# Out products of eight gated experts in three f32r passes, with split inputs, and one of them issued later

## The chip, the cores and the metric

One core of a Trainium2 chip. The metric is the device time of one execution of the whole program, in microseconds (us); lower is better. Engines: PE is TensorE, DVE is VectorE, ACT is ScalarE, POOL is GpSimd, SP is SyncE, which issues the DMAs. 2048 tokens of width 128 pass through two layers of attention and experts.

## The reference, cut to what matters

The change is in the last stage, the experts of the second layer. The reference sorts the tokens by expert; the kernel computes the same sum over all eight experts with a gate that is zero for the six that a token did not choose.

```python
def _L1_ffn_ref(inputs, gate_kernel, w0, w1, wo):
    E = 8; TOPK = 2; D = 128; F = 512
    gate_logits = jnp.einsum('bsd,de->bse', inputs, gate_kernel)
    weights, selected_experts = jax.lax.top_k(gate_logits, TOPK)
    weights = jax.nn.softmax(weights.astype(jnp.float32), axis=-1).astype(dtype)
    ...
    layer_1 = _gmm(sorted_hidden, w0, onehot)
    layer_2 = _gmm(sorted_hidden, w1, onehot)
    intermediate = jax.nn.silu(layer_1) * layer_2
    layer_3 = _gmm(intermediate, wo, onehot)
    unsort = jnp.take(layer_3, jnp.argsort(sort_idx), axis=0)
    combined = unsort * jnp.ravel(weights)[:, None]
    out = jnp.sum(combined.reshape(-1, TOPK, D), axis=1)
...
x = x + gb * _L1_ffn_ref(h, L1_ffn_gate_kernel, L1_ffn_w0, L1_ffn_w1, L1_ffn_wo)
```

## The kernel before

Everything lies transposed, features on the 128 partitions and tokens along the free dimension. `swiglu_experts` (L1179) runs a loop over pairs of experts, `Fori` over three rounds and a fourth written out (`experts`, L1208). In a round, u = 0 is the even and u = 1 the odd expert; each works through four blocks of 512 tokens (b, QB = 512), and each block through four units (f), one for every 128 of the 512 hidden features. The five engines run this order each for itself and meet at semaphores.

One unit on PE (`hidden_products`, L1258) is a product with w0 into `a_ps` and one with w1 into `b_ps`. The input of the second is the block's source times its gate, made by POOL (`gated`, L1242). Each product is three passes (`product`, L1252): the f32 operands are split into a high part, rounded to the short format f32r, and a low part, the rest; high x high, high x low and low x high are added up in PSUM. ACT makes the high parts with a copy (`weights_high` L1291, `gated_high_part` L1295) and DVE the low parts with a subtraction (`weights_low` L1323, `gated_low_part` L1327). ACT then applies silu to `a_ps` (L1307), and DVE multiplies it with `b_ps` into `hidden` (L1343). `a_ps` and `b_ps` have two buffers each: a unit's product waits for the silu, or the multiplication, of the unit two before it.

`out_products` (L1266) multiplies a block's four hidden tiles with wo and adds them to `o_ps`, which holds the sum over experts for all four blocks. It uses f32 operands as they are; PE runs such a product as two instructions. It is issued one block late, after the units of the next block, but after an expert's last block it follows at once, so that two stand together there.

SP loads an expert's w0, w1, gates (spread over the partitions) and wo (`load`, L1216 to L1220) into one of two sets of buffers. A set is reloaded when the out products of its expert are done (L1228 and L1229, waiting on `s_o`). ACT and DVE split the next expert's weights in the second block of the expert that runs (`f == 2 and b == 1`, L1311 and L1346); ACT waits there for all four DMAs of that load.

Of the kernel before, what the change touches and what calls it, by code (L numbers as in the profile page):

```python
# [12 lines left out]
F32 = mybir.dt.float32  # L13
BF16 = mybir.dt.bfloat16
F32R = mybir.dt.float32r
U32 = mybir.dt.uint32
ALU = mybir.AluOpType
ACT = mybir.ActivationFunctionType
# [24 lines left out]
P = 128; S = 2048; H = 16; HD = 8  # L43
QB = 512
NT = S//P
NB = S // QB
# [22 lines left out]
UNITS = [(n, c, t) for n, c in CHUNKS for t in range(4*c+4)]  # L69
# [323 lines left out]
D = P  # L393
# [785 lines left out]
def swiglu_experts(nc, tag, c, src, rows, rows_dram, w0, w1, wo, gain, x):  # L1179
# [5 lines left out]
    F = 4  # L1185
    with ExitStack() as ctx:  # L1186
        sb = lambda n, s, d=F32: ctx.enter_context(nc.sbuf_tensor(tag + n, s, d))
        sem = c.semaphores.of(tag)
        ps = lambda n, s: ctx.enter_context(nc.psum_tensor(tag + n, s, F32))
        w_sb = sb("w_sb", [P, 2, 2, F * P]); wo_sb = sb("wo_sb", [P, 2, F, D])  # L1190
        w_high = sb("w_high", [P, 2, 2, F * P], F32R); w_low = sb("w_low", [P, 2, 2, F * P], F32R)
        src_high = sb("src_high", [P, S], F32R); src_low = sb("src_low", [P, S], F32R)
        gates = sb("gates", [P, 2, S]); gated = sb("gated", [P, 2, QB])
        gated_high = sb("gated_high", [P, 2, QB], F32R); gated_low = sb("gated_low", [P, 2, QB], F32R)
# [4 lines left out]
        s_w_high = sem("w_high_ready"); s_w_low = sem("w_low_ready")  # L1199
        s_gated = sem("src_gated"); s_g_high = sem("gated_high_ready"); s_g_low = sem("gated_low_ready")  # L1200
        s_a = sem("a_ready"); s_b = sem("b_ready"); s_silu = sem("silu_ready"); s_hidden = sem("hidden_ready")
        s_o = sem("o_ready"); s_x = sem("x_ready")
        UNITS = NB * F

        AHEAD = 2
        block = ctx.enter_context(nc.Block())

        def experts(engine, body):  # L1208

            with engine.Fori(0, E // 2 - 1) as it: body(it, False)  # L1210
            body(E // 2 - 1, True)
# [18 lines left out]
        @block.gpsimd  # L1230
        def _(pool):
            pool.memset(zeros[:, :], 0.0).then_inc(s_zero, 1)

            def body(it, last):
                for u in range(2):
                    for b in range(NB):
                        cols = slice(b * QB, (b + 1) * QB)
                        n = it * 2 * NB + (u * NB + b)
                        if b == 0: pool.wait_ge(s_load[u], it * 64 + 64)

                        pool.wait_ge(s_g_low, n + (AHEAD - 1))
                        pool.tensor_tensor(gated[:, b % 2, :], src[:, cols], gates[:, u, cols], ALU.mult).then_inc(s_gated, 1)  # L1242
            experts(pool, body)

        @block.tensor
        def _(pe):
            pe.wait_ge(s_zero, 1)
            for b in range(NB):
                pe.matmul(o_ps[:, b, :], zeros[:, 0:P], zeros[:, :], start=True, stop=True)
            pe.wait_ge(s_src_low, NB)  # L1250

            def product(dst, w, high, low):  # L1252

                pe.matmul(dst, w_high[w], high, start=True, stop=False)  # L1254
                pe.matmul(dst, w_high[w], low, start=False, stop=False)  # L1255
                return pe.matmul(dst, w_low[w], high, start=False, stop=True)  # L1256

            def hidden_products(u, b, f, U):  # L1258

                cols, mine = slice(b * QB, (b + 1) * QB), slice(f * P, (f + 1) * P)  # L1260
                pe.wait_ge(s_silu, U + (AHEAD - 1))
                product(a_ps[:, f % 2, :], (slice(None), u, 0, mine), src_high[:, cols], src_low[:, cols]).then_inc(s_a, 1)
                pe.wait_ge(s_hidden, U + (AHEAD - 1))
                product(b_ps[:, f % 2, :], (slice(None), u, 1, mine), gated_high[:, b % 2, :], gated_low[:, b % 2, :]).then_inc(s_b, 1)

            def out_products(u, b, n):  # L1266
                pe.wait_ge(s_hidden, n * F + (F + AHEAD))
                for f in range(F):
                    mm = pe.matmul(o_ps[:, b, :], wo_sb[:, u, f, :], hidden[:, b % 2 * F + f, :], start=False, stop=True, skip_group_check=True)  # L1269
                mm.then_inc(s_o, 1)  # L1270

            def body(it, last):
                for u in range(2):
                    pe.wait_ge(s_load[u], it * 64 + 64)
                    pe.wait_ge(s_w_low, it * 4 + 2 * (u + 1))
                    for b in range(NB):
                        n = it * 2 * NB + (u * NB + b)
                        pe.wait_ge(s_g_low, n + (1 + AHEAD))
                        for f in range(F): hidden_products(u, b, f, n * F + f)
                        if b: out_products(u, b - 1, n - 1)  # L1280
                    out_products(u, NB - 1, n)
            experts(pe, body)

        @block.scalar
        def _(act):
            act.sem_inc(s_silu, AHEAD)

            def weights_high(u, loads):
                act.wait_ge(s_load[u], loads)
                for w in range(2):  # L1290
                    act.activation(w_high[:, u, w, :], w_sb[:, u, w, :], ACT.Copy).then_inc(s_w_high, 1)  # L1291

            def gated_high_part(n, parity):
                act.wait_ge(s_gated, n + 1)
                act.activation(gated_high[:, parity, :], gated[:, parity, :], ACT.Copy).then_inc(s_g_high, 1)  # L1295

            for b in range(NB):
                act.activation(src_high[:, b * QB:(b + 1) * QB], src[:, b * QB:(b + 1) * QB], ACT.Copy).then_inc(s_src_high, 1)
            weights_high(0, 64)
            gated_high_part(0, 0)  # L1300

            def body(it, last):
                for k in range(2 * UNITS):
                    u, b, f = k // UNITS, k // F % NB, k % F
                    act.wait_ge(s_a, it * 2 * UNITS + (k + 1))

                    act.activation(silu[:, k % 4, :], a_ps[:, k % 2, :], ACT.Silu).then_inc(s_silu, 1)  # L1307
                    ends = last and u == 1

                    if f == 1 and not (ends and b == NB - 1): gated_high_part(it * 2 * NB + (u * NB + b + 1), (b + 1) % 2)  # L1310
                    if f == 2 and b == 1 and not ends: weights_high(1 - u, it * 64 + 64 * (u + 1))  # L1311
            experts(act, body)

        @block.vector
        def _(dve):
            dve.sem_inc(s_hidden, AHEAD)
            dve.sem_inc(s_g_low, AHEAD)

            def weights_low(u, n):

                for w in range(2):
                    dve.wait_ge(s_w_high, n + (w + 1))
                    dve.tensor_tensor(w_low[:, u, w, :], w_sb[:, u, w, :], w_high[:, u, w, :].bitcast(F32), ALU.subtract).then_inc(s_w_low, 1)  # L1323

            def gated_low_part(n, parity):
                dve.wait_ge(s_g_high, n + 1)
                dve.tensor_tensor(gated_low[:, parity, :], gated[:, parity, :], gated_high[:, parity, :].bitcast(F32), ALU.subtract).then_inc(s_g_low, 1)  # L1327

            for b in range(NB):
                cols = slice(b * QB, (b + 1) * QB)  # L1330
                dve.wait_ge(s_src_high, b + 1)
                dve.tensor_tensor(src_low[:, cols], src[:, cols], src_high[:, cols].bitcast(F32), ALU.subtract).then_inc(s_src_low, 1)
            weights_low(0, 0)
            gated_low_part(0, 0)

            def body(it, last):
                for k in range(2 * UNITS):
                    u, b, f = k // UNITS, k // F % NB, k % F
                    U = it * 2 * UNITS + k
                    dve.wait_ge(s_silu, U + (1 + AHEAD))  # L1340

                    dve.wait_ge(s_b, U + 1)
                    dve.tensor_tensor(hidden[:, b % 2 * F + f, :], silu[:, k % 4, :], b_ps[:, k % 2, :], ALU.mult).then_inc(s_hidden, 1)  # L1343
                    ends = last and u == 1
                    if f == 1 and not (ends and b == NB - 1): gated_low_part(it * 2 * NB + (u * NB + b + 1), (b + 1) % 2)
                    if f == 2 and b == 1 and not ends: weights_low(1 - u, it * 4 + 2 * (u + 1))  # L1346
            experts(dve, body)
            dve.wait_ge(s_o, E * NB)
            for b in range(NB):
                cols = slice(b * QB, (b + 1) * QB)  # L1350
                dve.scalar_tensor_tensor(out=x[:, cols], in0=o_ps[:, b, :], scalar=gain, in1=x[:, cols],  # L1351
                                         op0=ALU.mult, op1=ALU.add).then_inc(s_x, 1)
# [301 lines left out]
```

## Time and profile before

| | us |
|---|---|
| median of 3 runs | 2244.93 |
| lowest and highest of them | 2236.66 and 2254.56 |
| the profiled execution | 2248.31 |
| its span, first to last instruction | 2246.5 |

The rows in the section further on come from the profiled execution. Times are us from the span's start unless ns is said. An instruction's duration runs to its modelled or recorded end, and the next one on the same engine can start somewhat before that. The granted clock is TensorE's, as a share of 2.4 GHz. In brackets at the end of a row of the timeline stands how long the engine had been idle and what ended that.

### The profile page before, as it was taken

To read this page: it belongs to the slowest core of one execution; us is meant where nothing else is said; L and a number is where in the kernel's file an instruction comes from. 1 tells how busy PE (TensorE), PEld (TensorE's weight loads), DVE (VectorE), ACT (ScalarE), POOL (GpSimd) and SP (SyncE) were. 2 spreads that over 40 slices of the span, in tenths; PEclk is the share of its full clock that TensorE was granted. 3 is DMA by queue.
4 is the path that set the end of the run, shared out by engine and by line. 5 is a ranking of instruction groups with operands and counts; after the bars stand their busy time and mean duration, and the time that the engine had idled before them with its cause. 6 is when DMAs were issued, how large, how long until landed. Compare 5 with 4: busy or idle time off the path is not lost. (4 is left out here: it accounts for less than half of the span.)

```text
span 2246.5 us, 32170 instructions
## 1 busy us (share of the span) xinstructions
PE 1960.8 (87%) x11916; PEld 992.8 (44%) x11918; DVE 1397.3 (62%) x2930; ACT 1016.3 (45%) x1617; POOL 107.5 (5%) x206
## 2 busy tenths in 40 slices
PE   6498899998977796999999798489999998599998
PEld 3233333334333434777773333223333335466665
DVE  3498888982772476565567534588888972444343
ACT  2356676773432342434430223256666773333332
POOL 0100000001000000000000000100000001111110
PEclk9689999997987798999999698689999996799999
DMA  2601111001001003000000000611111001102110
GB/s 83 169 15 46 51 43 39 21 25 57 0 0 44 0 26 106 1 1 1 1 1 0 1 0 1 173 29 40 43 39 39 25 31 46 67 33 66 39 59 19
DMA packets 48176, 83.28 MB, mean 37 GB/s; under 512 B 9184, under 2 KB 26392, under 8 KB 46616
## 3 DMA queue, kind: packets, MB, share of 16 engines
q1 hardware_dynamic: 48032, 81.36, 12.1%
q8 instruction: 90, 1.47, 0.3%
q14 instruction: 54, 0.44, 0.1%
HBM read 46.41 MB, written 34.67 MB: 36 GB/s over the span
## 5 line engine op out<-in xcount | busy, mean ns | idle before, releaser
L263 DVE TENSOR_REDUCE att_pmax<-att_p 128x1 f32<-128x512 f32 (+3 forms) x1280 | 697.6, 604 | 139.8 <-PE att_p L319 95.9
L297 ACT ACTIVATE att_probs<-att_s 128x1024 f32<-128x1024 f32 (+3 forms) x640 | 539.5, 898 | 313.5 <-PE att_s L332 214.3
L316 PE MATMUL att_p<-att_kb,att_qb 64*128 64x512 bf16 (+3 forms) x1280 | 362.2, 380 | 70.7 <-DMA att_qb<-in_q_const 47.5
L332 PE MATMUL att_s<-att_qb,att_kb 64*128 64x512 bf16 (+3 forms) x1280 | 290.7, 374 | 35.0 <-DMA att_qb<-att_turned 31.6
L351 PE MATMUL att_acc<-att_probs,vb 128*9 128x512 f32 (+3 forms) x2560 | 312.1, 541 | 0.0
L316 PEld LDWEIGHTS att_p<-att_kb,att_qb 64*128 64x128 bf16 x1280 | 100.7, 95 | 367.7 <-DVE att_pmax L263 314.2
L1343 DVE TENSOR_TENSOR exp_hidden<-exp_silu,exp_b_ps 128x512 f32<-128x512 f32 x128 | 88.0, 687 | 161.4 <-PE exp_b_ps L1256 159.4
L1058 ACT ACTIVATE moa_probs<-moa_s_ps,moa_negmax 128x512 f32<-128x512 f32 x128 | 87.9, 698 | 201.9 <-DVE moa_negmax L1028 201.9
L1307 ACT ACTIVATE exp_silu<-exp_a_ps 128x512 f32<-128x512 f32 x128 | 76.5, 597 | 177.0 <-PE exp_a_ps L1256 177.0
L999 PE MATMUL moa_acc<-moa_turned,values 128*128 128x128 f32 x1024 | 143.6, 284 | 4.8 <-DVE moa_turned L1018 3.0
L977 PE MATMUL moa_s_ps<-keys,queries 128*128 128x512 f32 (+3 forms) x352 | 127.4, 487 | 14.7 <-PEq L870 12.9
L999 PEld LDWEIGHTS moa_acc<-moa_turned,values 128*128 128x128 f32 x1024 | 125.3, 193 | 31.3 <-DVE moa_turned L1018 25.5
L319 PE MATMUL att_p<-consts_bf 64*128 64x128 bf16 x1024 | 132.1, 230 | 0.0
L332 PEld LDWEIGHTS att_s<-att_qb,att_kb 64*128 64x128 bf16 x1280 | 86.7, 96 | 75.3 <-DMA att_qb<-att_turned 34.5
L1269 PE MATMUL exp_o_ps<-exp_hidden,exp_wo_sb 128*128 128x512 f32 x256 | 113.7, 592 | 0.0
L319 PEld LDWEIGHTS att_p<-consts_bf 64*128 64x128 bf16 x1024 | 87.9, 101 | 26.6 <-issue 7.7
L336 PE MATMUL att_s<-consts_bf 64*128 64x128 bf16 x1024 | 95.8, 219 | 0.0
L475 ACT ACTIVATE ln_squares<-ln_centred 128x512 f32<-128x512 f32 x36 | 22.5, 626 | 142.9 <-DVE ln_centred L451 142.9
L1026 DVE TENSOR_REDUCE moa_pmax<-moa_s_ps 128x1 f32<-128x512 f32 x128 | 82.1, 682 | 5.2 <-PE moa_s_ps L981 3.0
L1034 DVE TENSOR_REDUCE moa_total<-moa_sums 128x1 f32<-128x4 f32 x32 | 5.0, 157 | 121.5 <-ACT moa_probs L1058 121.5
L336 PEld LDWEIGHTS att_s<-consts_bf 64*128 64x128 bf16 x1024 | 68.9, 95 | 20.0 <-issue 0.9
L977 PEld LDWEIGHTS moa_s_ps<-keys,queries 128*128 128x128 f32 x352 | 57.5, 195 | 40.5 <-issue 29.7
(219 smaller groups left out, 2639.1 us busy)
## 6 DMA issues: line engine op xcount, KB each, us to landing
o_parts<-att_o_sb SPq DMA_DIRECT2D x64, 256.0 KB, 2.4
exp_gates<-gate_rows SPq DMA_DIRECT2D x8, 1024.0 KB, 6.0
att_kb<-k_rows SPq DMA_DIRECT2D x32, 192.0 KB, 3.6
att_qb<-q_rows SPq DMA_DIRECT2D x32, 192.0 KB, 3.7
att_strips<-o_parts SPq DMA_DIRECT2D x16, 256.0 KB, 3.1
band<-near_band SPq DMA_DIRECT2D x8, 512.0 KB, 4.2
exp_w_sb<-in_L_ffn_w SPq DMA_DIRECT2D x16, 256.0 KB, 2.8
q_rows<-qkv_part_h SPq DMA_DIRECT2D x6, 512.0 KB, 4.7
```

The lines of the kernel that those rows point to most:

```text
L263: dve.tensor_reduce(pmax[:, k%2, h, i-4*b, k0//QB:k0//QB+1], p1[:, bank, 0:w], AX.X, ALU.max).then_inc(s_free, 1)
L297: act.activation(probs[:, x%N_PROBS, :, 0:w], s2[:, x%2, :, 0:w], ACT.Exp).then_inc(s_exp, 1)
L316: mm = pe.matmul(p1[:, bank, 0:w], qb[head(h), u, i*P:(i+1)*P], kb[head(h), u, k0:k0+w], start=True, stop=True)
L319: mm = pe.matmul(p1[:, bank, w-P:w], c.ident_halves[head(h), part, :], c.mask_q[head(h), part, :], start=False, stop=True, skip_group_chec ...
L332: mm = pe.matmul(s2[:, e%2, h, 0:w], kb[head(h), u, t*P:(t+1)*P], qb[head(h), u, b*QB+f:(b+1)*QB], start=True, stop=True)
L336: mm = pe.matmul(s2[:, e%2, h, 0:P], c.ident_halves[head(h), part, :], c.mask_k[head(h), part, :], start=False, stop=True, skip_group_chec ...
L351: mm = pe.matmul(acc[strip:strip+HD+1, f:QB], vb[:, 2*n+h, t, :], probs[:, e%N_PROBS, h, 0:w], start=(t == 0 or (t == 1 and b > 0)), stop= ...
L977: mm = pe.matmul(s_ps[:, k, a - k0:z - k0], q, keys[:, which, a:z], start=(a == k0), stop=True, skip_group_check=True)
L999: mm = pe.matmul(acc[:, i % 2, 0:P], values[:, 4 * k + j, :], turned[:, k, j * P:(j + 1) * P], start=(k == 0 and j == 0), stop=(k == C - 1 ...
L1058: act.activation(probs[:, i % 2, k * QB:(k + 1) * QB], s_ps[:, k, :], ACT.Exp, bias=negmax[:, i % 2:i % 2 + 1], accum_out=sums[:, i % 2, k ...
L1269: mm = pe.matmul(o_ps[:, b, :], wo_sb[:, u, f, :], hidden[:, b % 2 * F + f, :], start=False, stop=True, skip_group_check=True)
L1343: dve.tensor_tensor(hidden[:, b % 2 * F + f, :], silu[:, k % 4, :], b_ps[:, k % 2, :], ALU.mult).then_inc(s_hidden, 1)
```

## The change

The out products' operands are split as well: wo into `wo_high` (a third ACT copy in `weights_high`) and `wo_low` (a third DVE subtraction in `weights_low`), and each hidden tile into `hidden_high`, copied by ACT after the silu of the next unit, and `hidden_low`, subtracted by POOL. An out product is then three passes of f32r operands for each hidden tile, and PE waits for each tile's low part. POOL's gating moves ahead: the one of the next block stands before the four subtractions of the block. DVE's multiplication waits, before it overwrites a hidden tile, for POOL's subtraction of the tile eight units earlier. The even expert's last out product is issued after the units of the odd expert's first block; the odd expert's stands at the end of the round, as before.

```diff
+        wo_high = sb("wo_high", [P, 2, F, D], F32R); wo_low = sb("wo_low", [P, 2, F, D], F32R)
+        hidden_high = sb("hidden_high", [P, 2 * F, QB], F32R); hidden_low = sb("hidden_low", [P, 2 * F, QB], F32R)
...
@@ gpsimd
+            pool.sem_inc(s_h_low, 2 * F)
+            def gate(n, u, b, loads):
+                cols = slice(b * QB, (b + 1) * QB)
+                if b == 0: pool.wait_ge(s_load[u], loads)
+                pool.wait_ge(s_g_low, n + (AHEAD - 1))
+                pool.tensor_tensor(gated[:, b % 2, :], src[:, cols], gates[:, u, cols], ALU.mult).then_inc(s_gated, 1)
+            def hidden_low_part(U, slot):
+                pool.wait_ge(s_h_high, U + 1)
+                pool.tensor_tensor(hidden_low[:, slot, :], hidden[:, slot, :], hidden_high[:, slot, :].bitcast(F32), ALU.subtract).then_inc(s_h_low, 1)
+            gate(0, 0, 0, 64)
...
-                        if b == 0: pool.wait_ge(s_load[u], it * 64 + 64)
-                        pool.wait_ge(s_g_low, n + (AHEAD - 1))
-                        pool.tensor_tensor(gated[:, b % 2, :], src[:, cols], gates[:, u, cols], ALU.mult).then_inc(s_gated, 1)
+                        if not (last and u == 1 and b == NB - 1):
+                            if b < NB - 1: gate(n + 1, u, b + 1, 0)
+                            else: gate(n + 1, 1 - u, 0, it * 64 + 64 * (u + 1))
+                        for f in range(F): hidden_low_part(n * F + f, b % 2 * F + f)
@@ tensor
             def out_products(u, b, n):
-                pe.wait_ge(s_hidden, n * F + (F + AHEAD))
                 for f in range(F):
-                    mm = pe.matmul(o_ps[:, b, :], wo_sb[:, u, f, :], hidden[:, b % 2 * F + f, :], start=False, stop=True, skip_group_check=True)
+                    slot = b % 2 * F + f
+                    pe.wait_ge(s_h_low, n * F + (2 * F + f + 1))
+                    pe.matmul(o_ps[:, b, :], wo_high[:, u, f, :], hidden_high[:, slot, :], start=False, stop=False, skip_group_check=True)
+                    pe.matmul(o_ps[:, b, :], wo_high[:, u, f, :], hidden_low[:, slot, :], start=False, stop=False, skip_group_check=True)
+                    mm = pe.matmul(o_ps[:, b, :], wo_low[:, u, f, :], hidden_high[:, slot, :], start=False, stop=True, skip_group_check=True)
                 mm.then_inc(s_o, 1)
...
-                    pe.wait_ge(s_w_low, it * 4 + 2 * (u + 1))
+                    pe.wait_ge(s_w_low, it * 6 + 3 * (u + 1))
...
                         if b: out_products(u, b - 1, n - 1)
-                    out_products(u, NB - 1, n)
+                        elif u: out_products(0, NB - 1, n - 1)
+                out_products(1, NB - 1, n)
@@ scalar
+                act.activation(wo_high[:, u, :, :], wo_sb[:, u, :, :], ACT.Copy).then_inc(s_w_high, 1)
+            def hidden_high_part(U, slot):
+                act.wait_ge(s_hidden, U + (1 + AHEAD))
+                act.activation(hidden_high[:, slot, :], hidden[:, slot, :], ACT.Copy).then_inc(s_h_high, 1)
...
                     if f == 2 and b == 1 and not ends: weights_high(1 - u, it * 64 + 64 * (u + 1))
+                    if k: hidden_high_part(it * 2 * UNITS + (k - 1), (k - 1) % (2 * F))
+                hidden_high_part(it * 2 * UNITS + (2 * UNITS - 1), (2 * UNITS - 1) % (2 * F))
@@ vector
+                dve.wait_ge(s_w_high, n + 3)
+                dve.tensor_tensor(wo_low[:, u, :, :], wo_sb[:, u, :, :], wo_high[:, u, :, :].bitcast(F32), ALU.subtract).then_inc(s_w_low, 1)
...
+                    dve.wait_ge(s_h_low, U + 1)
                     dve.tensor_tensor(hidden[:, b % 2 * F + f, :], silu[:, k % 4, :], b_ps[:, k % 2, :], ALU.mult).then_inc(s_hidden, 1)
...
-                    if f == 2 and b == 1 and not ends: weights_low(1 - u, it * 4 + 2 * (u + 1))
+                    if f == 2 and b == 1 and not ends: weights_low(1 - u, it * 6 + 3 * (u + 1))
```

## Rows read from the trace of the kernel before

**Rows 1.** The page: span; busy time of each engine (share), instructions.

```profile
span 2246.5 us, 32170 instructions
PE 1960.8 (87%) x11916; PEld 992.8 (44%) x11918; DVE 1397.3 (62%) x2930; ACT 1016.3 (45%) x1617; POOL 107.5 (5%) x206
```

**Rows 2.** Stretches: from:to, length, busy per engine, granted clock, DMA share, GB/s.

```profile
2021.80:2057.30 35.50, 35.50 (x129) 24.09 (x128) 15.16 (x22) 12.69 (x22) 5.16 (x4) 1.00 0.16 52
```

**Rows 3.** Chain that ended last, by time: start, length, engine, output, line.

```profile
1955.97 0.43 PE exp_b_ps L1256
...
1982.64 6.87 PE exp_o_ps L1269 x16
...
2003.84 0.23 PE exp_a_ps L1254
...
2009.29 3.43 PE exp_o_ps L1269 x8
2012.72 0.23 PE exp_a_ps L1254
```

**Rows 4.** Timeline of one unit, and the next unit's multiplication: start, length, instruction.

```profile
1957.90 0.40 PE L1254 MATMUL exp_a_ps<-exp_src_high,exp_w_high 128*128 128x512 f32 x1
...
1958.79 0.60 ACT L1307 ACTIVATE exp_silu<-exp_a_ps 128x512 f32<-128x512 f32 x1 [0.79 <-PE exp_a_ps L1256]
...
1959.54 0.69 DVE L1343 TENSOR_TENSOR exp_hidden<-exp_silu,exp_b_ps 128x512 f32<-128x512 f32 x1 [0.68 <-PE exp_b_ps L1256]
...
1960.90 0.69 DVE L1343 TENSOR_TENSOR exp_hidden<-exp_silu,exp_b_ps 128x512 f32<-128x512 f32 x1 [0.67 <-PE exp_b_ps L1256]
```

**Rows 5.** Tile exp_gated, and line 551: count, ns min/median/max, first and last start.

```profile
L1242 POOL TENSOR_TENSOR exp_gated<-h,exp_gates x32: 1266/1296/1708, 1946.7 to 2206.9; 128x512 f32<-128x512 f32 x32
L1295 ACT ACTIVATE exp_gated_high<-exp_gated x32: 622/623/630, 1948.0 to 2219.6; 128x512 fp32r<-128x512 f32 x32
L1327 DVE TENSOR_TENSOR exp_gated_low<-exp_gated,exp_gated_high x32: 678/684/686, 1950.1 to 2220.5; 128x512 fp32r<-128x512 f32 x32
...
L551 POOL TENSOR_TENSOR qkv_part_l<-qkv_rest,qkv_part_m x16: 1151/1154/1159, 59.7 to 1416.3; 128x512 bf16<-128x512 f32 x16
```

**Rows 6.** Timeline of ACT around the weights' copies, second block of the first odd expert.

```profile
1998.40 0.60 ACT L1307 ACTIVATE exp_silu<-exp_a_ps 128x512 f32<-128x512 f32 x1 [0.24 <-PE exp_a_ps L1256]
1999.67 1.15 ACT L1291 ACTIVATE exp_w_high<-exp_w_sb 128x512 fp32r<-128x512 f32 x2 [0.67 <-DMA exp_wo_sb<-in_L_ffn_wo]
```

**Rows 7.** DMA issues: tiles, count, size, median us to landing; timeline of SP.

```profile
exp_wo_sb<-in_L_ffn_wo SPq DMA_DIRECT2D x8, 256.0 KB, 8.2
...
1991.15 0.39 SPq L1220 DMA_DIRECT2D exp_wo_sb<-in_L_ffn_wo  x1
```

**Rows 8.** Timelines of POOL and DVE where they overlap, and the stage's first pass.

```profile
1946.70 1.27 POOL L1242 TENSOR_TENSOR exp_gated<-h,exp_gates 128x512 f32<-128x512 f32 x1 [11.83 <-DMA exp_wo_sb<-in_L_ffn_wo]
1947.21 1.31 DVE L1323 TENSOR_TENSOR exp_w_low<-exp_w_sb,exp_w_high 128x512 fp32r<-128x512 f32 x1 [9.61 <-ACT exp_w_high L1291]
1947.92 1.71 POOL L1242 TENSOR_TENSOR exp_gated<-h,exp_gates 128x512 f32<-128x512 f32 x1
...
1950.92 0.79 PE L1254 MATMUL exp_a_ps<-exp_src_high,exp_w_high 128*128 128x512 f32 x1 [12.29 <-DVE exp_gated_low L1327]
...
2008.04 0.69 DVE L1343 TENSOR_TENSOR exp_hidden<-exp_silu,exp_b_ps 128x512 f32<-128x512 f32 x1
2008.05 1.30 POOL L1242 TENSOR_TENSOR exp_gated<-h,exp_gates 128x512 f32<-128x512 f32 x1 [6.95 <-DVE exp_gated_low L1327]
```

**Rows 9.** Stretches around two gaps of PE in other stages; columns as in rows 2.

```profile
777.80:780.10 2.30, 0.03 (x1) 0.00 (x0) 1.65 (x4) 0.00 (x0) 0.00 (x0) 1.00 0.00 0
780.20:783.50 3.30, 3.29 (x9) 0.93 (x10) 1.28 (x2) 1.25 (x2) 0.00 (x0) 1.00 0.00 0
...
1373.30:1376.60 3.30, 3.30 (x4) 1.11 (x4) 0.69 (x1) 0.53 (x1) 0.00 (x0) 0.50 0.01 2
```

**Rows 10.** Timeline of PE: the first matmul after the second of these gaps.

```profile
1373.27 3.61 PE L428 MATMUL ln_mean_ps<-x,consts 128*128 128x512 f32 x4 [2.84 <-PEq L38]
```

More of the change, by code:

```diff
@@ L1201, in swiglu_experts @@
         s_a = sem("a_ready"); s_b = sem("b_ready"); s_silu = sem("silu_ready"); s_hidden = sem("hidden_ready")
-        s_o = sem("o_ready"); s_x = sem("x_ready")
+        s_h_high = sem("hidden_high_ready"); s_h_low = sem("hidden_low_ready"); s_o = sem("o_ready"); s_x = sem("x_ready")
         UNITS = NB * F
@@ L1236, in body @@
                     for b in range(NB):
-                        cols = slice(b * QB, (b + 1) * QB)
                         n = it * 2 * NB + (u * NB + b)
-                        if b == 0: pool.wait_ge(s_load[u], it * 64 + 64)
-                        pool.wait_ge(s_g_low, n + (AHEAD - 1))
-                        pool.tensor_tensor(gated[:, b % 2, :], src[:, cols], gates[:, u, cols], ALU.mult).then_inc(s_gated, 1)
+                        if not (last and u == 1 and b == NB - 1):
+                            if b < NB - 1: gate(n + 1, u, b + 1, 0)
+                            else: gate(n + 1, 1 - u, 0, it * 64 + 64 * (u + 1))
+                        for f in range(F): hidden_low_part(n * F + f, b % 2 * F + f)
             experts(pool, body)
```

## The prediction

> **What bounds the kernel now.** I read the page first, then the last stage alone. The page gives one core whose TensorE is busy 87% of a span of 2246.5 us; the profiled execution took 2248.31 us, so 1.8 us lie around the span, and it stands 3.4 us above the median of the runs (2244.93) [rows 1]. The change touches only the last stage, which fills 1945 to 2246, so every other stage is left alone, and the question is what bounds this one. The view by stretches (35.5 us for one expert) shows TensorE busy 35.50 of 35.50 us at granted clock 1.00, with DVE at 15.2, ACT at 12.7 and POOL at 5.2 us [rows 2]. So TensorE sets the pace without a gap, and the other engines have room. The chain of waits says what it spends its time on: four units of six short passes (0.23 us each), then eight passes of the out product in 3.43 us, which is 0.429 each; the first pass of a block comes every 8.88 us, and where two out products stand together they take 6.87 [rows 3].
>
> **Part 1, the out products.** Each block loses 8 passes (3.43) and gets 12 of the form that the hidden products have now: same 128x128 weights and 512 columns, in the format f32r. Those come one every 1.36 / 6 = 0.227 us, since multiplications on DVE start 1.36 us apart, one per unit [rows 4]. So a block costs 12 x 0.227 = 2.72 instead of 3.43, 0.71 less, and 32 blocks give **-22.7 us**. That is also the ceiling: nothing else is removed.
>
> **Part 2, the splits beside it.** Added are 128 copies on ACT (0.623 by the row of the same form), 128 subtractions on POOL (1.296 by the row of its product, same shape), and per expert one more copy and one more subtraction (0.623 and 0.68) [rows 5]. None runs on TensorE; what hides them is the block of 5.44 + 2.72 = 8.16 us, if the chain through them is shorter. I count from the first pass of a block n. From [rows 4], silu of a unit starts 0.89 and ends 1.49 after its first pass, and hidden is written 2.33 after it. ACT and DVE start the next instruction about 0.53 and 0.60 after the one before (two copies take 1.15) [rows 6]. Then:
> - ACT: silu 0 ends 1.49; copy of the last hidden of block n-1 to 2.1. POOL: its subtraction 2.15 to 3.45, then the gating of block n+1, which is now queued behind it, to 4.75.
> - ACT waits in its order for that gating: gated copy 4.8 to 5.4, copy of hidden 0 to 6.0, silu 2 to 6.6, copy 1 to 7.2, silu 3 to 7.8, copy 2 to 8.5. DVE: gated_low to 6.1, hidden 2 to 7.4, hidden 3 to 8.6.
> - POOL: subtractions 0 to 2 from 6.1 to 10.0, and the last one at 8.16 + 2.15, as in the round before.
>
> What TensorE needs from this: gated_low at 8.16 (6.1), hidden 2 at 8.85 (7.4), silu 3 at 9.53 (7.8), hidden 3 at 10.2 (8.6), and for the out product at 13.6 a last subtraction at 11.6. All are ahead by 1.5 us or more, so in a steady block the splits cost nothing. The tightest thing is POOL's own round, five operations and 1.35 us in which it waits for two copies on ACT: 5 x 1.28 + 1.35 = 7.75 of 8.16. The wait of DVE's multiplication for the subtraction two blocks back is met long before. The price of POOL's subtraction is not shown with an f32r output: its rows at this shape span 1.15 (a subtraction to bf16) to 1.71 [rows 5, 8]; I take 1.296, the row nearest in form.
>
> **Part 3, out product of the last block issued later.** The out product of an even expert's last block now stands after the four units of the next expert's first block. SP waits for it before it issues the load of the expert after next, four DMAs. Today the pair of out products ends at 1989.51, and ACT can copy the new weights at 1999.67, after 0.67 us of waiting for the DMA: 10.2 us later [rows 3, 6]. The last of the four DMAs is issued at 1991.15, and eight such land in a median of 8.2 us [rows 7], which makes 9.8. I take 9.9 from the release to ACT's copy. ACT reaches this copy after silu 2 of the second block, 9.5 us after the load was released (1998.40 + 0.60) [rows 6]. That cover goes: the load is released at the first pass of the odd expert's second block, and ACT is there by 6.6. It waits until 9.9, and silu 3 is queued behind it. Three weight copies (3 x 0.53) start copy 1 at 11.5, silu 3 runs 12.0 to 12.6, and TensorE, which wants silu 3 at 9.53, stands until about 12.65: **3.1 us** (3.0 to 3.4 by the two ends of the landing). This comes in three loop rounds, since the last loads nothing: **+9.3**.
>
> For the loads of odd experts the release stays at the end of a round, 5.44 us ahead of the second block, so they have landed at 4.5 when ACT comes by 6.6. Here the third copy counts: silu 3 ends at 9.3, 0.25 us in time, and hidden 3, behind three subtractions on DVE, 0.15 in time. I take 0; if one of them is held up as the 1.31 us one is [rows 8], it is some 0.6 in each of four, 2.5 in all.
>
> **Part 4, the end of a round.** The odd expert's last out product must follow at once. Counted from that block's first pass, its out products are due at 8.16, 8.84, 9.5 and 10.2, and the subtractions end at 7.4, 8.7, 9.9 and 11.2: it ends at 11.9 instead of 10.9, **1.1 us** in three rounds, **+3.3**. In the last round no gating precedes them and the last ends at 8.7, so it costs nothing.
>
> **Part 5, the clock.** Stalls of 3 us are new to this stage. Elsewhere in the trace a gap of 2.84 us in dense work is followed by 3.3 us at granted clock 0.50; after a gap of 2.3 us it stayed at 1.00 [rows 9, 10]. At 0.50 (1.2 instead of 2.4 GHz) this stage's passes take 0.43 instead of 0.23 [rows 3], so 3.3 us lose 3.3 x (1 - 0.227 / 0.43) = 1.6. I take that for each of the three stalls, **+4.8** (bounds: none, and two such stretches in a row, 9.4). The end of a round has gaps below 0.8 us; I take 0, with 4.8 as the other end if each is followed by such a stretch.
>
> **Part 6, the start.** One more copy and subtraction stand ahead of the first pass, which now waits for the chain of weight copies, subtractions and gated_low (the first subtraction starts at 1947.21, the first pass at 1950.92) [rows 8]. The subtraction adds **+0.6**.
>
> **Sum.** -22.7 + 9.3 + 3.3 + 4.8 + 0.6 = -4.7: the profiled execution goes from 2248.3 to 2243.6, and the median from 2244.9 to **2240.2**.
>
> **Rivals.**
> - *The gain lands.* The landing does not stall TensorE and the clock stays up, because the load is quicker or ACT arrives later than I count. Against it: in today's order ACT already comes 0.67 us too early at one of these loads [rows 6], and it cannot pass it. -22.7 + 3.3 + 0.6 = -18.8: 2226.
> - *POOL becomes the bound* (the other side). Place: its round of five operations and 1.35 us. My sum breaks even when a block costs 8.16 + 4.7 / 32 = 8.31, that is at 1.39 us an operation. At the 1.71 of [rows 8] a block takes 9.9, 1.0 more than today's 8.88, and 32 of them give +33: 2278, with the other stalls hidden in it. For it: 0.1 us of slack in an operation. Against it: of 32 products on POOL one took 1.71 and the median is 1.296 [rows 5].
> - *DVE holds POOL up once a block.* In [rows 8] DVE's subtraction (two SBUF inputs) starts beside one POOL product and takes 1.31 us, and the next product, of which it covers the beginning, takes 1.71. DVE's multiplication has one input in PSUM; it began at 2008.04 beside a POOL product of 2008.05 and took 0.69 against 1.30, so it is not held. Left is gated_low, once a block: 0.68 on POOL's round gives 8.43, 0.27 over 8.16, some 28 times +7.5 on my forecast: 2248. I have it almost past (it ends at 6.1, when POOL starts), so I give it little.
>  The Trainium skill, "GPSIMD Engine Reference", Specifications, says that POOL shares its SBUF interfaces with VectorE and contends with instructions that have two SBUF inputs; the trace agrees by 1.71 against 1.27. The same page, Engine selection, advises VectorE for such element-wise work, as about twice as fast; by that the 128 subtractions would be put on DVE, and the rows have 0.684 against 1.296.
> - *The passes don't get shorter*: 0.43 each as at the low clock, 12 x 0.43 = 5.16 a block, 32 x 1.73 = +55: 2300. Against it: the same form runs at 0.227 for 256 products.
>
> **How the numbers follow.** Forecast 0.55; gain lands 0.20; POOL the bound 0.12; DVE holds POOL 0.10; passes not shorter 0.03. The range reaches from the landed gain (2226) to a POOL operation of 1.5 us (a block of 8.85, no gain left, and losses of 18: 2263); what is outside is most of the 0.15 of the two worst and a little below. The forecast's own range, with 3.0 to 3.4 for the stalls, 0 to 9.4 for the clock and up to 7.3 for what I took as 0, is 2235 to 2253. A change of 1% (22 us) is about what a measurement of this kernel can tell from none, as its runs spread over 18 us. The ceiling of 22.7 makes faster by over 1% hardly possible: 0.04. Slower by over 1% needs POOL above 1.5 us or the long passes: 0.11. Within 1%: 0.85.
>
> **What would show it.** Right: out passes 0.227 apart; one gap of about 3 us on TensorE in the first units after a loop round's sixth block, three times, behind ACT's wait for the DMA of the weights, with granted clock 0.50 after it; a wait of about 1 us in the last out product of three rounds; other blocks of 8.2 us. Wrong: POOL's subtraction above 1.39, TensorE waiting for POOL in steady blocks, or no wait of ACT for the DMA.

## The result and the profile after

| | before | after |
|---|---|---|
| median of the comparison, us | 2249.74 (4 runs) | 2284.91 (4 runs) |
| lowest and highest, us | 2236.66 and 2291.16 | 2276.08 and 2296.28 |
| the profiled execution, us | 2248.31 | 2283.48 |

The ratio is 1.0179 [1.0103, 1.0255]; it leaves out the one execution of before at 2291.16, which was slow. Forecast was 2240.2, with a range of 2226 to 2263: the kernel measured slower, and outside the range. The profiled executions are 35.2 us apart.

**After A**, the page (busy time of each engine, and the granted clock in 40 slices of 57 us):

```profile
span 2281.7 us, 32888 instructions
PE 1987.9 (87%) x12044; PEld 1021.0 (45%) x12046; DVE 1400.7 (61%) x2938; ACT 1082.6 (47%) x1753; POOL 271.8 (12%) x334
PEclk8689999996987656999999979679999998799999
```

The page alone misleads. Against [rows 1] TensorE is busy 27.1 us longer with 128 more matmuls, and POOL 164 us longer; one would look for the loss in the changed stage. The clock row has a dip to 5 and 6 in its 14th to 16th slice, at 740 to 910 us. The changed stage lies behind 1990.

**After B**, stretches (from:to, length, busy of PE, PEld, DVE, ACT, POOL, granted clock, DMA share, GB/s): the stage at 785, the changed stage from its first pass to the start of DVE's last additions, one expert in it, and what follows two stalls:

```profile
785.00:800.00 15.00, 14.88 (x21) 3.21 (x22) 5.32 (x8) 3.44 (x5) 0.00 (x0) 0.51 0.00 0
800.00:878.00 78.00, 78.00 (x106) 16.55 (x106) 35.68 (x54) 17.86 (x26) 0.00 (x0) 0.50 0.00 0
1992.00:2273.40 281.40, 271.34 (x1152) 219.81 (x1152) 122.42 (x180) 168.10 (x310) 202.86 (x158) 0.97 0.12 40
2062.00:2097.00 35.00, 34.68 (x151) 27.86 (x150) 16.02 (x24) 22.59 (x42) 26.27 (x21) 1.00 0.15 53
2046.10:2051.60 5.50, 5.50 (x13) 4.34 (x14) 2.15 (x4) 2.85 (x6) 4.66 (x4) 0.50 0.00 0
2187.60:2191.60 4.00, 4.00 (x11) 3.09 (x12) 2.01 (x3) 1.92 (x4) 4.00 (x4) 0.57 0.00 0
```

The same two stages in before:

```profile
784.00:800.00 16.00, 16.00 (x42) 4.06 (x40) 13.49 (x21) 6.87 (x10) 0.00 (x0) 1.00 0.00 1
800.00:830.00 30.00, 30.00 (x77) 7.71 (x76) 25.22 (x39) 13.06 (x19) 0.00 (x0) 1.00 0.00 1
1950.90:2238.30 287.40, 287.32 (x1024) 194.68 (x1024) 118.79 (x174) 102.41 (x175) 38.77 (x30) 0.99 0.12 39
```

The changed stage became shorter: 281.4 instead of 287.4, 6.0 less. It starts 41.1 us later (1992.0 instead of 1950.9), and 41.1 - 6.0 = 35.1 is the difference of the two executions. So the loss lies ahead of the changed stage. It is in one that the change doesn't touch, the queries of the first layer's attention over experts: for every 512 columns a product in f32 with the queries' weights (L831) and two products over 32 rows that make masks (L834).

**After C**, the tiles (count, ns min/median/max, first and last start):

```profile
L831 PE MATMUL queries_q_ps<-normed,q_w x64: 1057/1061/1222, 785.1 to 877.9; 128*128 128x512 f32 x64
...
L1241 POOL TENSOR_TENSOR exp_gated<-h,exp_gates x32: 1271/1294/1712, 1987.2 to 2257.5; 128x512 f32<-128x512 f32 x32
...
L1245 POOL TENSOR_TENSOR exp_hidden_low<-exp_hidden,exp_hidden_high x128: 1278/1298/1852, 1998.0 to 2269.7; 128x512 fp32r<-128x512 f32 x128
```

The same products of the queries in before:

```profile
L831 PE MATMUL queries_q_ps<-normed,q_w x64: 592/630/697, 780.2 to 830.0; 128*128 128x512 f32 x64
```

The 64 products took 92.8 us from first to last start instead of 49.8: **43.0 us more**, at granted clock 0.50 throughout instead of 1.00 (1.2 and 2.4 GHz). TensorE counts as busy all along, so no idle time points at it. The queries began 4.9 us later in after, and what lies between them and the changed stage took 6.8 us less: 4.9 + 43.0 - 6.8 = 41.1.

**After D**, timeline (start, length, instruction; in brackets the idle time ahead and what ended it): PE at the entry to the queries, then ACT, SP and PE around the first stall of the changed stage, with the first pass of some blocks, and the two other stalls:

```profile
785.12 1.91 PE L831 MATMUL queries_q_ps<-normed,q_w 128*128 128x512 f32 x2 [2.38 <-PEq L1578]
786.97 1.03 PE L834 MATMUL queries_mask_ps<-moa_rows_bf,consts_bf 32*128 32x512 bf16 x2
787.92 2.08 PE L831 MATMUL queries_q_ps<-normed,q_w 128*128 128x512 f32 x2
...
2032.55 0.39 PE L1268 MATMUL exp_a_ps<-exp_src_high,exp_w_high 128*128 128x512 f32 x1
2032.90 0.36 SPq L1219 DMA_DIRECT2D exp_w_sb<-in_L_ffn_w  x1
2038.25 0.58 ACT L1330 ACTIVATE exp_silu<-exp_a_ps 128x512 f32<-128x512 f32 x1
2040.71 0.39 PE L1268 MATMUL exp_a_ps<-exp_src_high,exp_w_high 128*128 128x512 f32 x1
2043.34 1.15 ACT L1309 ACTIVATE exp_w_high<-exp_w_sb 128x512 fp32r<-128x512 f32 x2 [4.51 <-DMA exp_wo_sb<-in_L_ffn_wo]
2044.40 0.61 ACT L1310 ACTIVATE exp_wo_high<-exp_wo_sb 128x512 fp32r<-128x512 f32 x1
2044.92 0.61 ACT L1314 ACTIVATE exp_hidden_high<-exp_hidden 128x512 fp32r<-128x512 f32 x1
2045.44 0.57 ACT L1330 ACTIVATE exp_silu<-exp_a_ps 128x512 f32<-128x512 f32 x1
2046.06 0.80 PE L1268 MATMUL exp_a_ps<-exp_src_high,exp_w_high 128*128 128x512 f32 x1 [3.83 <-ACT exp_silu L1330]
...
2055.60 0.39 PE L1268 MATMUL exp_a_ps<-exp_src_high,exp_w_high 128*128 128x512 f32 x1
2064.89 0.39 PE L1286 MATMUL exp_o_ps<-exp_hidden_high,exp_wo_low 128*128 128x512 f32 x1
2065.32 0.50 PE L1284 MATMUL exp_o_ps<-exp_hidden_high,exp_wo_high 128*128 128x512 f32 x1
2066.57 0.50 PE L1284 MATMUL exp_o_ps<-exp_hidden_high,exp_wo_high 128*128 128x512 f32 x1 [0.28 <-POOL exp_hidden_low L1245]
2067.38 0.45 PE L1268 MATMUL exp_a_ps<-exp_src_high,exp_w_high 128*128 128x512 f32 x1
...
2117.38 0.50 PE L1268 MATMUL exp_a_ps<-exp_src_high,exp_w_high 128*128 128x512 f32 x1 [2.08 <-ACT exp_silu L1330]
2187.56 0.50 PE L1268 MATMUL exp_a_ps<-exp_src_high,exp_w_high 128*128 128x512 f32 x1 [2.76 <-ACT exp_silu L1330]
```

The same entry to the queries in before:

```profile
780.21 1.10 PE L831 MATMUL queries_q_ps<-normed,q_w 128*128 128x512 f32 x2 [2.39 <-PEq L1550]
```

TensorE had stood for 2.38 us ahead of the queries in after and for 2.39 in before: the same gap. In the one execution the clock fell behind it and stayed low for the whole stage, in the other it stayed up.

What stands ahead of the gap is not the same. These are stretches of the keys, the stage ahead of the queries, two in after and then one in before (columns as in After B):

```profile
772.70:777.70 5.00, 5.00 (x12) 3.17 (x13) 1.15 (x3) 0.69 (x1) 0.00 (x0) 0.50 0.00 0
778.50:782.60 4.10, 4.10 (x27) 3.09 (x25) 2.96 (x6) 1.74 (x3) 0.00 (x0) 1.00 0.00 0
```

```profile
770.60:780.20 9.60, 7.23 (x40) 5.14 (x41) 6.10 (x13) 2.75 (x4) 0.00 (x0) 1.00 0.00 0
```

In after the keys began at half clock, and the full clock came some 6 us into them; in before it was back ahead of their first product.

So two theories stood against each other:
- **Theory A**: at this gap each execution falls to one side or the other, whichever kernel it is. The change then costs nothing there, and is worth what the changed stage shows.
- **Theory B**: the change (its code, or the buffers' new places) causes the slower queries.

### The profile page after: what moved, and what is told of

Its sections match the earlier page's. It is cut to its first block and busy times, and to the rows that moved or that the text cites. A ratio compares the mean times of both kernels' runs of the same rounds, so it can differ in the third digit from the quotient of the medians.

```text
span 2281.7 us, 32888 instructions
## 1 busy us (share of the span) xinstructions
PE 1987.9 (87%) x12044; PEld 1021.0 (45%) x12046; DVE 1400.7 (61%) x2938; ACT 1082.6 (47%) x1753; POOL 271.8 (12%) x334
## 5 line engine op out<-in xcount | busy, mean ns | idle before, releaser
L1245 POOL TENSOR_TENSOR exp_hidden_low<-exp_hidden,exp_hidden_high 128x512 fp32r<-128x512 f32 x128 | 165.4, 1319 | 78.1 <-ACT exp_hidden_high L1314 77.9
L244 POOL TENSOR_TENSOR att_split<-att_negmax,att_nothing 128x8 bf16<-128x8 f32 x64 | 12.9, 202 | 808.3 <-DVE att_negmax L267 808.3
L551 POOL TENSOR_TENSOR qkv_part_l<-qkv_rest,qkv_part_m 128x512 bf16<-128x512 f32 x16 | 18.5, 1155 | 634.0 <-ACT qkv_part_m L543 634.0
L1314 ACT ACTIVATE exp_hidden_high<-exp_hidden 128x512 fp32r<-128x512 f32 x128 | 79.7, 623 | 1.0 <-DVE exp_hidden L1371 1.0
```

The source lines that it names most:

```text
L1245: pool.tensor_tensor(hidden_low[:, slot, :], hidden[:, slot, :], hidden_high[:, slot, :].bitcast(F32), ALU.subtract).then_inc(s_h_low, 1)
```

## The experiments

Executions are compared by level: in all comparisons together the unchanged kernel before ran 80 times, and its times fall into three groups with nothing between them: 35 from 2236 to 2255 (mean 2244.2), 37 from 2282 to 2302 (mean 2291.7), 8 from 2334 to 2347 (mean 2340.4). The steps are 47.5 and 48.7 us.

**Both kernels again, unchanged** (six executions each).

> The kernel before, unchanged. The changed kernel's profile has the experts' stage shorter (first pass to last pass 281 us against 287), but the queries of the first layer's expert attention, a stage that the change does not touch, took 93 us at granted clock 0.50 against 50 us at 1.00. Theory A: whether that stage runs at half clock is decided anew in each execution, by the idle gap of TensorE ahead of it, and has nothing to do with the change. Then executions of this kernel too come in two groups, near 2245 us (mean granted clock 0.90) and near 2290 us (0.875). Rival B: it comes with the changed program. Then all executions here lie within 2236 to 2255.

> The changed kernel, unchanged. Theory A (clock of the queries' stage decided in each execution): two groups, near 2240 us at a mean clock of 0.90 and near 2284 us at 0.875. Rival B (tied to the changed program): all executions near 2284 us with a mean clock of 0.87 to 0.88.

The kernel before took 2237.57 to 2254.43 five times and 2293.43 once; the kernel after 2234.58 and 2243.56, and 2271.29 to 2294.43 four times. After has the lowest level too, so theory B falls in its strict form. That the change shifts the odds is not excluded: 8 of the 10 executions of after were at the middle level, against 45 of 80 of before above the lowest. The traces speak for such a shift. In both of after alone (After D, and the one at 2294.43 here, whose 64 products take 1078 ns in the median) the full clock came some 6 us after the keys' first product, and fell at the entry to the queries; in both of before alone it was back 1.4 us ahead of that product, and stayed. Over all thirteen traces of this document, the six of before and its versions are of the early kind (back 1.1 to 2.0 us ahead, read in steps of half a us), and of the seven of after and its versions six are of the late kind (5.9 to 6.4 us behind), all but d4. What in the changed program does that is not shown.

The profiled execution of this run of before is the one at 2293.43, and shows something that I had not expected. Stretches of it, columns as in After B:

```profile
787.00:837.00 50.00, 49.87 (x126) 12.88 (x126) 40.44 (x61) 21.30 (x31) 0.00 (x0) 1.00 0.00 1
1197.00:1290.00 93.00, 92.68 (x128) 20.70 (x128) 44.03 (x63) 0.00 (x0) 0.00 (x0) 0.51 0.00 0
```

Here the queries ran at 1.00, and the attention's output products (`moa_out`, also f32 products with masks over 32 rows) at 0.51, for 93 us. From the first to the last of the 64 output products it is 96.7 us instead of 52.7. There are two such stages, and either alone gives the middle level. So a time near 2290 does not say which of the two was slow, and no trace of before alone has slow queries. The gaps of TensorE ahead of the output products are short; the timeline of the same execution:

```profile
1189.89 1.09 PE L991 MATMUL moa_turn_ps<-consts,moa_probs 128*128 128x128 f32 x8 [1.28 <-DVE moa_probs L1043]
1191.67 1.16 PE L999 MATMUL moa_acc<-moa_turned,values 128*128 128x128 f32 x8 [0.69 <-DVE moa_turned L1018]
...
1197.07 1.02 PE L1088 MATMUL mo_mask_ps<-moa_rows_bf,consts_bf 32*128 32x512 bf16 x4 [0.62 <-PEq L949]
...
1199.19 1.10 PE L1097 MATMUL mo_o_ps<-mo_routed,o_w 128*128 128x512 f32 x1 [0.25 <-DVE mo_routed L1111]
```

The clock was 1.00 until the last of these and 0.51 behind it. In the profiled execution of before the same four gaps stand there; the clock fell behind the second (0.55 from 1185.1 to 1188.6), was back at 1189 and stayed at 1.00 through the stage.

**The gap ahead of the queries filled**, in before and in after (six executions each): six f32 products whose result nobody reads, at the end of TensorE's keys.

```diff
+            for i in range(6):
+                pe.matmul(warm_ps[:, :], k_w, src[:, 0:QB], start=True, stop=True)
```

> The kernel before, with six more f32 products of 512 columns (results unused) at the end of TensorE's part of the keys' stage, so that the 2.4 us gap ahead of the queries is filled. Theory A: the queries' stage always starts and stays at clock 1.00; all executions near 2248 us (the products outlast the gap by some 3 us). Rival B says the same for this kernel. Should the gap not be what decides, executions near 2290 us are left.

> The changed kernel with the same six products ahead of the queries. Theory A: the queries' stage runs at clock 1.00 in 50 us and the whole takes 2242 us, 6 us (0.3%) less than the kernel before with the same products, as the experts' stage does. Rival B (something of the changed program slows the stages ahead, the clock being only its sign): 2270 to 2290 us, above the bridged kernel before by 1% or more.

After took 2228.34 to 2240.88 all six times, median 2238.44. The trace of c4 shows what the products do: the full clock came as late in the keys as in after, and yet the queries ran at 1.00 (630 ns in the median); d2, d3 and e2 below repeat it. Before took 2237.72 to 2245.9 four times, but 2290.54 and 2293.69 twice, where the expectation had all six near 2248: a miss. The output products can be that, as the execution above shows; these two have no trace. Since the output products were not held in c4 either, its six executions alone do not show that the middle level is gone.

**Both stages held**, in before (d1) and after (d2): also eight such products at the start of the output products (twelve executions each).

```diff
+            for i in range(8):
+                pe.matmul(o_ps[:, 1, :], o_w[:, 0, :], heads[:, 0, 0:QB], start=True, stop=True)
```

> The kernel before with both stages that were seen at half clock for 102 us (the queries, and the output products of the same attention) entered with TensorE busy: six f32 products at the end of the keys' stage, eight at the start of the output products, results unused. Theory A (the gap ahead of these two stages decides their clock): all executions near 2251 us (2245 and 6.9 for eight products of 0.86), none near 2290. If something else decides, some stay near 2290.

> The changed kernel with the same fourteen products. Theory A: 2245 us, 6 us (0.3%) below the kernel before with them, the worth of the experts' stage alone; stalls of TensorE behind ACT's wait for the weights' DMA, three of 2 to 4 us. Rival B (the change costs time elsewhere): equal or above it.

None of the 24 is near 2290: 2241.56 to 2259.64 (median 2253.28) and 2238.30 to 2249.18 (median 2243.48). Unchanged before ran 35 times on the same chip in between: 10 at 2237 to 2250, 25 from 2282 up. Now the change can be read: the ratio of the means is **0.9961 [0.9941, 0.9980]**, 8.9 us faster. The changed stage of each, columns as in After B:

```profile
1955.00:2241.10 286.10, 286.02 (x1024) 193.75 (x1024) 118.31 (x174) 101.92 (x175) 38.85 (x30) 0.99 0.12 39
```

```profile
1960.40:2239.10 278.70, 270.59 (x1152) 219.12 (x1152) 123.18 (x180) 168.24 (x310) 202.30 (x158) 0.98 0.12 40
```

7.4 us less, of the 22.7 that the passes could give. The next two say where the rest went.

**The load released earlier** (d3, twelve executions): d2, but SP waits for the last gating of the expert, not for its out products. These read the split copies of wo, so the gates are what is read last of the loaded buffers.

```diff
-                    sp.wait_ge(s_o, it * 2 * NB + (u + 1) * NB)
+                    sp.wait_ge(s_gated, it * 2 * NB + (u + 1) * NB)
```

> The changed kernel with the fourteen products, and SP issues an expert's load when the gating of the last block that reads the old gates is done, not when the out products are. The other buffers of the set have been split by then. If the late load is what takes back the gain, the three stalls (8.7 us in the profile) and the half clock behind them (some 3 us) go: 2233 us, 12 below the changed kernel with the products. If the stalls come from POOL's chain behind the moved out product, nothing changes: 2245.

Median 2233.27; ratio of means 0.9955 [0.9936, 0.9973] to d2, 0.9915 [0.9892, 0.9939] to d1. The stage, columns as in After B, and then ACT at the weights' copies:

```profile
1953.50:2220.80 267.30, 265.61 (x1152) 216.26 (x1152) 122.24 (x181) 168.03 (x310) 202.98 (x158) 0.99 0.12 42
```

```profile
1998.79 0.58 ACT L1335 ACTIVATE exp_silu<-exp_a_ps 128x512 f32<-128x512 f32 x1
1999.27 1.14 ACT L1314 ACTIVATE exp_w_high<-exp_w_sb 128x512 fp32r<-128x512 f32 x2
```

ACT goes from silu to the copy without the wait of After D, and TensorE's three stalls are gone. The stage loses 11.4 us against d2, and 286.1 - 267.3 = 18.8 of the 22.7 land.

**The out product at once again** (d4, twelve executions): d2, but the even expert's last out product follows its last block, as in before, and ACT copies that block's last tile right away.

```diff
-                        elif u: out_products(0, NB - 1, n - 1)
-                out_products(1, NB - 1, n)
+                    out_products(u, NB - 1, n)
...
-                    if k: hidden_high_part(it * 2 * UNITS + (k - 1), (k - 1) % (2 * F))
-                hidden_high_part(it * 2 * UNITS + (2 * UNITS - 1), (2 * UNITS - 1) % (2 * F))
+                    if k % UNITS: hidden_high_part(it * 2 * UNITS + (k - 1), (k - 1) % (2 * F))
+                    if k % UNITS == UNITS - 1: hidden_high_part(it * 2 * UNITS + k, k % (2 * F))
```

> The changed kernel with the fourteen products, and the even expert's last out product again at once after its units, so that the load is released as early as before; ACT copies that block's last hidden tile without waiting for the next silu. The late load's theory: the three stalls go (-8.7 and some 3 for the clock), and four waits of up to 1 us for POOL's last subtractions come: 2236 us. If the move hides more than it costs: 2245 or above.

Median 2241.33; ratio to d2 0.9992 [0.9975, 1.0009], no difference, where 9 us were expected (2236 against 2245): a miss. The stage is 276.0 us. The three stalls are gone, but now seven ends of an expert wait for POOL, each about 1.7 us long (the block takes 12.57 to 12.62 instead of 10.88), where four of up to 1 us were expected. Timeline of PE in the first of them:

```profile
1994.48 0.50 PE L1289 MATMUL exp_o_ps<-exp_hidden_high,exp_wo_high 128*128 128x512 f32 x1 [0.27 <-POOL exp_hidden_low L1250]
...
1995.72 0.50 PE L1289 MATMUL exp_o_ps<-exp_hidden_high,exp_wo_high 128*128 128x512 f32 x1 [0.28 <-POOL exp_hidden_low L1250]
...
1996.96 0.50 PE L1289 MATMUL exp_o_ps<-exp_hidden_high,exp_wo_high 128*128 128x512 f32 x1 [0.28 <-POOL exp_hidden_low L1250]
```

The products start 1.24 us apart, POOL's pace, instead of 0.68. So the move is worth about what its late load costs, and with the load released earlier it pays: 276.0 - 267.3 = 8.7 us of the stage.

**The gap made longer** (e1, before, four executions): TensorE waits at the entry to the queries for eight copies on ACT, each behind the last.

```diff
+            pe.wait_ge(s_gap, 8)
...
+            for k in range(8):
+                if k: act.wait_ge(s_gap, k)
+                act.activation(all_q[:, k % 2, :], src[:, 0:QB], ACT.Copy).then_inc(s_gap, 1)
```

> The kernel before, with the gap of TensorE ahead of the queries made longer: TensorE waits for eight copies on ACT, one after the other, of 0.65 us each. If that gap decides the clock of the stage, the queries take 93 us at granted clock 0.50 in every execution: at least 2293 us (2245 + 5 + 43), or 2336 where the output products run slow too, and none near 2250. If the stage's clock is set by something else, the gap costs its 5 us and executions near 2250 us remain.

All four are at the middle level, 2293.92 to 2301.32, as theory A wants it. The entry, and stretches with the columns of After B:

```profile
787.75 2.08 PE L832 MATMUL queries_q_ps<-normed,q_w 128*128 128x512 f32 x2 [7.67 <-ACT queries_all_q L842]
```


```profile
787.80:820.00 32.20, 32.20 (x44) 6.83 (x44) 13.35 (x20) 7.34 (x11) 0.00 (x0) 0.50 0.00 0
820.00:880.00 60.00, 60.00 (x83) 12.79 (x82) 26.95 (x41) 13.96 (x21) 0.00 (x0) 0.50 0.00 0
```

**The long gap, with mask products over 128 rows** (f1, ten executions): as e1, but the masks' products read 128 rows instead of 32. The masks then hold other values, so the queries that are picked are wrong.

```diff
-                    mm = pe.matmul(mask_ps[:, i % 2 * 2 + k, :], c.pick_bf[0:32, EA * (1 + k) + e, :], rows_bf[:, cols], start=True, stop=True)
+                    mm = pe.matmul(mask_ps[:, i % 2 * 2 + k, :], c.pick_bf[:, EA * (1 + k) + e, :], c.pick_bf[:, 0:4, :], start=True, stop=True)
```

> The kernel before with the longer gap ahead of the queries, and the queries' mask products with 128 rows of weights and inputs instead of 32 (the masks then hold other values, so the picked queries are wrong; count and size of the passes stay the same). If the products of 32 rows between the others are what keeps the clock at 0.50 once it has fallen, the clock now rises within the stage as it does in others, and the stage takes 50 us and a few: near 2255 us in all, or 2298 where the output products, which keep their 32 rows, run slow. If the f32 products or the waits keep it down, it stays at 2294.

All ten are at 2235.54 to 2252.78. Stretches, columns as in After B:

```profile
787.00:797.00 10.00, 8.75 (x20) 3.77 (x22) 4.74 (x8) 4.26 (x7) 0.00 (x0) 0.74 0.00 0
797.00:807.00 10.00, 9.55 (x28) 3.32 (x27) 8.85 (x14) 4.49 (x8) 0.00 (x0) 1.00 0.00 1
```

The clock fell behind the same gap of 7.67 us, and rose within the stage. So two things make the 43 us: a gap behind which the clock falls, and mask products beside which it does not come back. Their rows and their values were changed together here, so which of the two keeps it down was not told apart.

**The best version** (e2, six executions): d3 with four products at each of the two entries instead of six and eight.

> The changed kernel with the early load, and with four f32 products instead of six ahead of the queries and four instead of eight ahead of the output products (results unused). If four are enough, 2233 - 3.4 = 2230 us in all executions, the fastest of all, against 2253 of the kernel before with fourteen products; if they are too few, some executions lie 43 us higher.

Median 2227.26, ratio 0.9924 [0.9877, 0.9971] to the three executions of before at the lowest level in the same comparison, and none of its six is above 2236.20. After was not run beside it; its two executions at the lowest level took 2234.58 and 2243.56 (c2).

## Why the prediction missed

**The step that failed** is in the first part: "so every other stage is left alone". The code of the other stages is left alone, but not their time. After a gap of 2.4 us the queries run at one clock or the other, and of the four executions of the result one by its trace, and all by their times, went the slow way. 2240.2 + 43.0 gives 2283.2; 2284.91 was measured. The place stood in the prediction's own rows: [rows 9] shows that very gap, 2.30 us, with the clock at 1.00 behind it, beside a gap of 2.84 us behind which it fell. I read the pair as a price for the new stalls, and not as a sign that the first could end the other way. A length of the gap at which the clock falls does not come out of the traces: in d2 it fell behind a stall of 2.07 us (0.60 from 2012.9 to 2017.0), in after not behind one of 2.08 (1.00 from 2117.4 to 2121.4), and at the output products it fell behind gaps of at most 1.28. The three runs of before that were shown spread over 18 us, all at one level, and told nothing of it. A rival "the clock falls at that gap, +43" belonged in the list, and by it the range reached 2283.

The Trainium skill, "TensorE: Matmul & The Clock Gate", Part 1, says that the same kernel gets a different count of slow matmuls from run to run, since the monitor runs freely of the kernel. The runs agree: one unchanged program, before, came out at three levels 47.5 and 48.7 us apart. The same part lets sustained work bring the full clock back; in After B 78 us without a gap ran at 0.50, so here the measurement decides, and f1 shows that it hangs on which mask products run.

**The steps of the changed stage held, with the sizes below.** How long a block takes is read from the starts of its first passes, every fourth of the 128 rows of L1268 (some in After D). Normal is 8.16 (2032.55 to 2040.71).

| term, us | forecast | after | d2 against d1 |
|---|---|---|---|
| out products (Part 1) | -22.7 | -23.2 | -23.2 |
| stalls and the slow clock behind them (Parts 3, 5) | 14.1 | 13.8 | 11.0 |
| end of a round (Part 4) | 3.3 | 3.7 | 3.7 |
| clock in the stage's first block | 0 | 0.0 | 1.5 |
| sum | -5.3 | -5.7 | -7.0 |
| stage from first pass to last addition | | -6.0 | -7.4 |

- Part 1: an expert of four blocks is 35.54 us in d1 and 32.64 in after, 2.90 less, eight times.
- Part 2: steady blocks take 8.16 and TensorE doesn't wait in them; POOL's subtraction is 1.298, as the gating beside it with 1.294 (After C); 1.296 was taken. Over 35 us of one expert (After B, 2062 to 2097) POOL is busy 26.3 and ACT 22.6, TensorE 34.7. The rivals "POOL becomes the bound" and "DVE holds POOL up" fall; single ones reached 1.852 without a wait of TensorE.
- Part 3: the chain is as forecast. SP issues the load behind the first pass of the odd expert's second block (2032.55 and 2032.90), ACT waits for it (4.51 us), silu 3 is queued behind three weight copies, TensorE waits for it. From the release to ACT's copy it was 10.8 us (2043.34 - 2032.55), 9.9 was taken. The stalls were 3.83, 2.08 and 2.76, together 8.7 (9.3 forecast). Loads of odd experts made no wait, as taken. The rival "the gain lands" falls for this order of the load; d3 shows it at 18.8 of 22.7. That this equals the rival's sum is in part luck: its terms on this stretch are -22.7 + 3.3 = -19.4, and in d3 the ends of the rounds cost 4.4 us instead of 3.3.
- Part 5: the clock fell behind the stalls of 3.83 and 2.76 us (After B), not behind that of 2.08: two falls instead of three. In d2 it fell behind 2.07 and 2.87, not behind 1.79. The three blocks with a stall are 6.73, 2.42 and 4.66 longer than 8.16; less the stalls, 2.9, 0.3 and 1.9 remain: 5.1 in all, 4.8 forecast.
- Part 4: the view of idle time understates it. In After D one wait of 0.28 us is named, yet the last two products start at 2065.32 and 2066.57, where 2064.89 + 0.23 = 2065.12 and 0.68 later, 2065.80, would be without a wait: 0.20 and 0.77 late. The round's last block takes 11.78 from 2055.60 to 2067.38, instead of 5.44 + 2 x 2.72 = 10.88, and the block behind it 0.10 more than its 5.44: 1.0, in the second round 1.8. 1.1 was forecast.
- Part 6: from the first weights' copy to the first pass it is 4.9 us instead of 4.4: +0.5, +0.6 forecast.

So with both stages held the forecast is near: d2 is 8.9 us below d1 (4.5 to 13.3), and 4.7 was forecast. At the middle level the means are 2283.9 (eight executions of after) and 2291.7, 7.8 us apart, but these need not have been slow in the same stage. The range was made from the terms of one stage, and the program's time has a term of 43 us that is decided elsewhere.

## What to carry to other kernels

Before a change of less than 2% is read, look whether the stages it doesn't touch ran at the same granted clock in both profiles; if one of them goes either way, hold it (a few products in the gap ahead of it) and compare again. When a consumer is moved later, look at what its end releases: here the load waited for an instruction that no longer read the buffer, and waiting for the real last reader was worth as much as the change itself. Read waits from the spacing of starts, as the idle time shows only a part.

## What the hardware showed that was not expected

- A stage can run at half clock from its first to its last instruction with TensorE busy without a gap (After B: 93 us at 0.50 or 0.51). With mask products over 128 rows, and other values, the clock rose within some 10 us (f1).
- The same gap of 2.4 us ended at either clock. Where products filled it to 0.8 us (six in c4, d2 and d3, four in e2) the clock stayed up, though it had come back as late as in the two traces where it fell behind 2.38.
- The clock also fell behind gaps of 0.25 to 1.28 us, and then stayed at 0.51 for 93 us (c1).
- An out product of three f32r passes takes 0.68 us, against 0.858 of one f32 product (two instructions of 0.429, [rows 3]); with the split on other engines that is a gain for TensorE at equal operands.
